# A grouped 1x1 convolution with GELU: the weights put into the rows of the first load

## The edit

The weights' matrix stands in front of the head's columns in one DRAM tensor of 128 rows of 1,152 values, and one DMA loads both into one SBUF tensor. The weights' own DMA, its semaphore and TensorE's wait for it are gone. The tensor `x` in DRAM loses the head's block, so its wide tiles begin 512 KB earlier in it; the output is as before.

```diff
--- before.py
+++ after.py
@@ -13,6 +13,7 @@
 HALVES = CORES // GROUPS
 IMAGES = BATCH // HALVES
 COLUMNS = IMAGES * PIXELS
+
 
 
 HEAD = 1024
@@ -67,17 +68,22 @@
     GELU = mybir.ActivationFunctionType.Gelu
     ADD = mybir.AluOpType.add
 
-    x = nc.dram_tensor("x", [C * COLUMNS], fp32, kind="ExternalInput").ap()
-    wc = nc.dram_tensor("wc", [C, C], fp32, kind="ExternalInput").ap()
+    x = nc.dram_tensor("x", [C * (COLUMNS - HEAD)], fp32, kind="ExternalInput").ap()
+    wc_head = nc.dram_tensor("wc_head", [C, C + HEAD], fp32, kind="ExternalInput").ap()
     out = nc.dram_tensor("out", [C * COLUMNS], fp32, kind="ExternalOutput").ap()
 
-    def dram(tensor, u):
-        block = tensor[C * first_column(u):C * (first_column(u) + width(u))]
+    def in_dram(u):
+        block = x[C * u * WIDE:C * (u + 1) * WIDE]
+        return block.rearrange("(c n) -> c n", c=C)
+
+    def out_dram(u):
+        block = out[C * first_column(u):C * (first_column(u) + width(u))]
         return block.rearrange("(c n) -> c n", c=C)
 
     with ExitStack() as ctx:
-        weights = ctx.enter_context(nc.sbuf_tensor("weights", [C, C], fp32))
-        head = ctx.enter_context(nc.sbuf_tensor("head", [C, HEAD], fp32))
+        weights_head = ctx.enter_context(nc.sbuf_tensor("weights_head", [C, C + HEAD], fp32))
+        weights = weights_head[:, :C]
+        head = weights_head[:, C:]
         places = ctx.enter_context(nc.sbuf_tensor("places", [C, PLACES, WIDE], fp32))
         parked = ctx.enter_context(nc.psum_tensor("parked", [C, WIDE], fp32))
         products = ctx.enter_context(nc.psum_tensor("products", [C, WORK_BANKS, BANK], fp32))
@@ -85,7 +91,6 @@
         def sem(name):
             return ctx.enter_context(nc.semaphore(name))
 
-        weights_loaded = sem("weights_loaded")
         loaded = {u: sem(f"loaded_{u if u >= 0 else 'head'}") for u in COMPUTED}
         stored = {u: sem(f"stored_{u if u >= 0 else 'head'}") for u in COMPUTED}
         product_ready = sem("product_ready")
@@ -111,26 +116,26 @@
 
         @block.sync
         def _(sp):
-            for u in COMPUTED[:PLACES + 1]:
-                sp.dma_start(cells(u, 0, width(u)), dram(x, u)).then_inc(loaded[u], DMA)
+            sp.dma_start(weights_head[:, :], wc_head).then_inc(loaded[HEAD_TILE], DMA)
+            for u in range(PLACES):
+                sp.dma_start(cells(u, 0, WIDE), in_dram(u)).then_inc(loaded[u], DMA)
             sp.wait_ge(sum_ready, sums_through(PARKED))
-            sp.dma_start(cells(SPARE, 0, WIDE), dram(x, SPARE)).then_inc(loaded[SPARE], DMA)
+            sp.dma_start(cells(SPARE, 0, WIDE), in_dram(SPARE)).then_inc(loaded[SPARE], DMA)
             for u in STORED:
                 sp.wait_ge(gelu_ready, gelus_through(u))
-                sp.dma_start(dram(out, u), result(u, 0, width(u))).then_inc(stored[u], DMA)
+                sp.dma_start(out_dram(u), result(u, 0, width(u))).then_inc(stored[u], DMA)
             for u in STORED:
                 sp.wait_ge(stored[u], DMA)
 
         @block.tensor
         def _(pe):
-            pe.wait_ge(weights_loaded, DMA)
             n = 0
             for u in COMPUTED:
                 pe.wait_ge(loaded[u], DMA)
                 for first in range(0, width(u), BANK):
                     if n >= WORK_BANKS:
                         pe.wait_ge(sum_ready, n - WORK_BANKS + 1)
-                    nc.tensor.matmul(product(u, n, first), weights[:, :], cells(u, first, BANK),
+                    nc.tensor.matmul(product(u, n, first), weights, cells(u, first, BANK),
                                      start=True, stop=True).then_inc(product_ready, 1)
                     n += 1
 
@@ -147,7 +152,6 @@
 
         @block.scalar
         def _(act):
-            act.dma_start(weights[:, :], wc).then_inc(weights_loaded, DMA)
             for u in ACTIVATED:
                 before = sums_through(u) - width(u) // BANK
                 if u == PARKED:
@@ -159,7 +163,7 @@
                 if u in REFILL_BEHIND:
                     late = REFILL_BEHIND[u]
                     act.wait_ge(stored[REFILL[late]], DMA)
-                    act.dma_start(cells(late, 0, WIDE), dram(x, late)).then_inc(loaded[late], DMA)
+                    act.dma_start(cells(late, 0, WIDE), in_dram(late)).then_inc(loaded[late], DMA)
 
     return nc
 
@@ -175,8 +179,8 @@
     for half in range(HALVES):
         for group in range(GROUPS):
             columns = parts[half, :, group].transpose(1, 0, 2).reshape(C, COLUMNS)
-            in_maps.append({"x": np.concatenate([columns[:, a:b].reshape(-1) for a, b in spans]),
-                            "wc": np.ascontiguousarray(wc[group])})
+            in_maps.append({"x": np.concatenate([columns[:, a:b].reshape(-1) for a, b in spans[1:]]),
+                            "wc_head": np.concatenate([wc[group], columns[:, :HEAD]], axis=1)})
 
     results = run_bass_kernel_spmd(build_program(), in_maps, core_ids=list(range(CORES))).results
```

## The computation

```python
CB = 4
CD = 128
B, C, H, W = x.shape
xr = jnp.transpose(x, (0, 2, 3, 1)).reshape(B, H, W, CB, CD)
out = jnp.einsum('bhwij,ijk->bhwik', xr, wc)
out = out.reshape(B, H, W, C).transpose(0, 3, 1, 2)
return jax.nn.gelu(x + out, approximate=False)
```

## Baseline

| | |
|---|---|
| time, median of 3 runs (lowest to highest) | 206.78 us (205.77 to 206.94) |
| the profiled execution's own time | 205.07 us |
| its span, slowest core (all cores 200.5 to 203.5) | 203.5 us |
| PE busy | 131.8 us (65%) |
| DVE busy | 88.6 us (44%) |
| ACT busy | 68.5 us (34%) |
| DMA | 6486 packets, 67.24 MB, mean 330 GB/s |

### Profiler output for the unedited kernel

One profiled execution on the slowest core, in us unless ns is written; L12 is line 12 of the kernel. 1 busy time (PEld: TensorE's weight loads), 2 busy tenths in 40 slices (PEclk: granted clock), 3 DMA queues, 4 the chain that ended last, 5 costly groups with the idle time before them and its releaser, 6 DMA issues.

```text
span 203.5 us, 1190 instructions; the slowest of 8 cores (200.5 to 203.5 us)
## 1 busy us (share of the span) xinstructions
PE 131.8 (65%) x256; PEld 40.7 (20%) x256; DVE 88.6 (44%) x128; ACT 68.5 (34%) x65; POOL 0.2 (0%) x4
## 2 busy tenths in 40 slices
PE   0569999999999999999999999808980000000000
PEld 0223323232322222222222222203220000000000
DVE  0124666666666666666676767602660000000000
ACT  0040246464645454545454545470542000000000
POOL 0000000000000000000000000000000000000000
PEclk9999999999999999999999999975997555555555
DMA  4999999999999999999999999999999999999995
GB/s 122 286 312 307 345 345 319 336 320 343 339 326 348 328 340 343 319 338 372 406 341 353 349 295 220 328 336 355 415 353 350 350 343 349 348 360 348 355 355 220
DMA packets 6486, 67.24 MB, mean 330 GB/s; under 512 B 720, under 2 KB 848, under 8 KB 1104
## 3 DMA queue, kind: packets, MB, share of 16 engines
q1 hardware_dynamic: 6048, 63.97, 92.8%
q10 hardware_dynamic: 432, 3.21, 5.0%
HBM read 33.62 MB, written 33.55 MB: 330 GB/s over the span
## 4 chain that ended last, share of the span: by engine, by line
PE 57%; DMA 14%; issue 3%; DVE 1%; ACT 1%; SPq 0%; DVEq 0%; ACTq 0%
PE products L133 53%; DMA places<-x 14%; PE parked L133 4%; DVE places L144 1%; ACT places L158 1%; SPq L115 0%; DVEq L142 0%; ACTq L156 0%
## 5 line engine op out<-in xcount | busy, mean ns | idle before, releaser
L133 PE MATMUL products<-places,weights 128*128 128x512 f32 x240 | 119.5, 620 | 11.3 <-DMA places<-x 6.6
L144 DVE TENSOR_TENSOR places<-products,places 128x512 f32<-128x512 f32 x120 | 83.0, 692 | 47.6 <-PE products L133 47.6
L158 ACT ACTIVATE places<-places 128x1024 f32<-128x1024 f32 x60 | 63.4, 1057 | 73.7 <-DVE places L144 73.7
L133 PEld LDWEIGHTS products<-places,weights 128*128 128x128 f32 x240 | 36.5, 190 | 94.2 <-issue 94.2
L133 PE MATMUL parked<-places,weights 128*128 128x512 f32 x12 | 8.6, 879 | 1.8 <-DMA places<-x 1.7
L133 PE MATMUL products<-head,weights 128*128 128x512 f32 x4 | 3.8, 1094 | 7.3 <-DMA weights<-wc 7.3
L144 DVE TENSOR_TENSOR parked<-parked,places 128x512 f32<-128x512 f32 x6 | 4.2, 700 | 6.2 <-PE parked L133 6.2
L144 DVE TENSOR_TENSOR head<-products,head 128x512 f32<-128x512 f32 x2 | 1.4, 692 | 10.4 <-PE products L133 10.4
L158 ACT ACT_TABLE_LOAD x1 | 1.3, 1283 | 11.9 <-DVE head L144 11.9
L133 PEld LDWEIGHTS parked<-places,weights 128*128 128x128 f32 x12 | 3.1, 275 | 8.1 <-issue 8.1
L158 ACT ACTIVATE places<-parked 128x1024 f32<-128x1024 f32 x3 | 2.8, 1016 | 0.0
## 6 DMA issues: line engine op xcount, KB each, us to landing
out<-places SPq DMA_DIRECT2D x21, 1536.0 KB, 50.2
places<-x SPq DMA_DIRECT2D x19, 1536.0 KB, 47.8
places<-x ACTq DMA_DIRECT2D x2, 1536.0 KB, 18.4
head<-x SPq DMA_DIRECT2D x1, 512.0 KB, 5.5
out<-head SPq DMA_DIRECT2D x1, 512.0 KB, 46.4
weights<-wc ACTq DMA_DIRECT2D x1, 64.0 KB, 6.0
```

The lines of the kernel that those rows point to most:

```text
L133: nc.tensor.matmul(product(u, n, first), weights[:, :], cells(u, first, BANK), start=True, stop=True).then_inc(product_ready, 1)
L144: nc.vector.tensor_tensor(total, product(u, n, first), cells(u, first, BANK), ADD).then_inc(sum_ready, 1)
L158: nc.scalar.activation(result(u, first, PIECE), source, GELU).then_inc(gelu_ready, 1)
```

## A guess before measuring

The prediction took the DMA engines to bound the kernel: 206.78 us less 0.4 us for the removed small packets gives about 206.4 us, 8 times in 10 between 204.8 and 208.2 us.

## On the chip

Run time went down by 0.81%.

The changed kernel takes 204.77 us (median of 6 runs, 204.40 to 204.97); the kernel before, run again beside it, 206.62 us (6 runs, 205.77 to 207.10). The ratio is 0.9919, with a 95% interval of 0.9893 to 0.9944: 0.8% faster, 1.7 us of 206.6.

What follows compares the result with a forecast made beforehand.

Steps and rivals of the forecast that it cites:

- DMA bounds the kernel: Whole kernel: the DMA engines are busy about 100% of every stretch from 5 us on and set the time.
- time won on TensorE is worth nothing: TensorE's start: the joined load may shift it some tenths either way; the wait for the first wide tile swallows that.
- The price of the small packets: DMA queues: 128 packets of 512 bytes go, saving 0.7 us at most, of which 0.4 us was taken.
- the DRAM layout as a gain: Overlapping loads and stores: forecast only as a loss, 2% of rate over 146 us, 2.9 us, to 209.7; slower by over 1%: 0.08.
- the 512 KB between input and output blocks: DRAM: input and output blocks stand 512 KB differently to each other, the reason given for a possible 2.9 us loss.
- The forecast's other way to a faster kernel: Stretch 120 to 140 us: at 347 instead of 293 GB/s, some 3 us less, about 203.5; faster by over 1%: 0.09.

## Review

### Why the forecast had the direction and not the size

**The cause.** The forecast was 0.4 us, to 206.4 us; measured were 204.77 us against 206.62, 1.7 us by the ratio of 0.9919. The main cause is not the transfer that the change removes. Moving the head out of `x` made that DRAM tensor 512 KB shorter than 32 MiB. With the changed kernel's `x` put back to 32 MiB, by 512 KB that no DMA reads, and nothing else altered, the gain was gone: 208.74 us against 207.63 us on the same chip. These are all the ratios to the kernel before, with intervals of 0.002 to 0.003 to either side. In brackets stands the ratio of the mean of the eight cores' spans, which I worked out from the same executions; its interval is 0.001 to 0.002. (For the chip of the first measurement the kernel before has such spans for one execution only.)

| length of x | weights by their own DMA | weights in the head's load |
|---|---|---|
| 32 MiB | 1 (the kernel before); 0.9998 [1.0007] with that DMA on SyncE's queue | 0.9991 [0.9996]; 0.9997 [0.9996] with the head's unread block behind |
| 32 MiB + 64 KB | 1.0007 [0.9996] | not run |
| 32 MiB + 512 KB | 0.9946 [0.9957] | 0.9942 [0.9953] |
| 32 MiB - 512 KB | 0.9962 [0.9964]; 0.9948 [0.9941] with the two DMAs out of one tensor | 0.9919 and 0.9921 [0.9947] (the change, on two chips) |

The six ratios of the five kernels with `x` 512 KB away from 32 MiB are all below 1 beyond their intervals; none of the four others is. The cleanest pair is the kernel before and the same kernel with 512 KB that nobody reads behind its input: 209.05 and 208.08 us. In brackets the two groups stand clear of each other: 0.9941 to 0.9964 against 0.9996 to 1.0007, and the change with 0.9947 is no faster than the others of its group.

**DMA bounds the kernel: held.** The forecast said that time won on TensorE is worth nothing. No run won time on TensorE alone, so that was not tested by itself. But on the slowest core before, the last GELU ends at 154.1 us, and for the 49 us behind it nothing but stores is left. The 16 DMA engines are busy 99% or more of every stretch from 20 to 190 us, on every core and in each kernel of this study; from 5 to 20 us it is 88% or more. The stretch of stores alone moves a mean of 351.1 GB/s per core before and 351.8 after. The Trainium skill, "HBM Reference", section "Specifications (TRN2)", gives about 358 GB/s as a core's share when both cores of a pair stream; the trace's 351 lies just under it and agrees.

**The price of the small packets, 0.4 us: not resolved.** Away from 32 MiB the kernels with a separate weights' DMA average 0.9952 (0.9962, 0.9946, 0.9948) and those with the joined load 0.9927 (0.9919, 0.9921, 0.9942). The difference, 0.0025 of 208 us, is 0.5 us. At 32 MiB the joined load gives 0.0006 on average, 0.1 us. The intervals overlap in both places. The means of the spans give less: 0.9954 with the separate DMA and 0.9950 with the joined load, 0.1 us. So 0 to 0.5 us is what can be said, and the spans point to its lower end. If the price is near 0, the forecast had the direction by luck: its only term for a gain was this one.

**What was left out of the sum: the DRAM layout as a gain.** The forecast named it only as the way to a slower kernel, by loads and stores that stand differently to each other, and put no term for it into the sum. It was the largest term, 1.0 us or more of 1.7 (0.48% on average over the three kernels that changed the length and kept the separate DMA), and its sign was the other one. The reason given for it, the 512 KB between input and output blocks, is only in part tested: with the wide tiles read at the changed offsets, but `x` padded back to 32 MiB, the ratio was 0.9997, so it is not how far a tile stands from the start of `x`. How far it stands from its output block no run shows. A layout can't be priced from the profile of one kernel; the honest form of that term would have been a spread to both sides. The measured time fell on the lower end of the range, 204.77 against 204.8 us, and it is the width of the range that reached it, not its mechanism.

**The forecast's other way to a faster kernel: not it.** The stretch from 120 to 140 us, which moved only 293 GB/s, might have sped up. It moved 312 GB/s on the slowest core after the change, but that is another core: the mean of all eight from 120 to 160 us was 341.9 GB/s before and 341.0 after.

**Where the time went.** The eight cores' mean rate rose from 334.9 to 340.0 GB/s between 20 and 60 us and from 347.8 to 350.8 between 60 and 120, and hardly changed from 120 to 190 us. Together with the 10 us before, that is 1.6 us by the stretches' lengths; the mean span of the same two profiles fell by 1.1 us. In the other runs' profiles the mean between 20 and 60 us was 326.6 to 330.4 GB/s for the four kernels at or within 64 KB of 32 MiB, and 328.9 to 333.8 for the five away from it: the same direction, but the two groups overlap, so one profile does not prove the stretch. The timed ratios carry the verdict.

**What stays open** is the mechanism behind the length. It may shift the tensors that follow `x` in a core's memory, or those of one core against its neighbour's; the records hold no addresses, and the length of `out`, which is 32 MiB in every run, was not varied. A simple packing of the tensors one behind the other, in the order of their declaration, would not explain it. By that, the joined load beside an `x` of 32 MiB and the kernel before with `x` 512 KB longer would read and write every wide tile at the same addresses, and their ratios are 0.9991 [0.9996] and 0.9946 [0.9957]. The Trainium skill, "DMA: Bandwidth & Descriptors", section "Latency and other measured facts", tells of a loss when the pitch from row to row in DRAM is a large power of two. The pitch of the wide tiles here is 12,288 bytes in all kernels, so that rule does not explain the difference; whether the two effects have one root no run here shows.

### What to carry to other kernels

When a change to a DMA-bound kernel also alters the length of a DRAM tensor, time the two apart: the same kernel with an unread pad is a run of two changed lines. Where a large input is 32 MiB on every core, it is worth a try to make it 512 KB longer; 64 KB did nothing here, and no other length was run. When a change is under 1%, compare the mean of all cores' spans beside the slowest core: here it told the two groups of kernels apart more clearly. The small load at the start, hidden by full DMA engines, was worth 0 to 0.5 us here.

### What the runs showed of the hardware

- 512 KB that no DMA reads, behind a 32 MiB input, made the kernel 0.5% faster (0.9946, interval 0.9921 to 0.9970); 64 KB did not (1.0007).
- From 10 to 20 us, the mean rate was 325 to 328 GB/s when the wide tiles began at the start of `x` and 306 to 316 when they began 512 KB behind it, in eleven profiles without exception, and it did not decide the end.
- In 43 of the 44 pairs of neighbouring cores in the eleven profiles, the core whose first matmul starts later has the longer span, and the slowest core is always such a one. The late cores' mean span is 1.2 to 2.8 us longer.
- The same small load of 64 KB landed 2.3 us after its issue when it stood first in SyncE's queue, and 6.0 us after it when it shared the engines with the head's load from another queue.
- The chips differ by more than the change: the kernel before took 206.6 us on one and 208.5 to 209.1 us on three others.
